# The first stage of a transformer kernel by token tiles instead of by superblocks

**Trace summary.** How to read it: one execution, slowest core, us unless ns; L and a number is a source line. 1 busy time by engine, 2 the same in 40 slices (tenths; PEclk the granted TensorE clock), 3 DMA queues, 4 the chain that set the end, 5 groups by cost and what they waited for, 6 DMA issues and landing times.

```text
span 1269.4 us, 31193 instructions; the slowest of 8 cores (1261.8 to 1269.4 us)
## 1 busy us (share of the span) xinstructions
PE 1203.3 (95%) x12544; PEld 710.7 (56%) x12544; DVE 466.3 (37%) x933; ACT 668.3 (53%) x764; POOL 258.7 (20%) x320
## 2 busy tenths in 40 slices
PE   2788999999999999999999989999999999999997
PEld 1565675867758576675755544444444444444443
DVE  5874233342333333333246737512221221122112
ACT  4766888888888888888876631111211121112111
POOL 2022212132122221220015787401000100000001
PEclk9999999999999999999989989999999999999999
DMA  8764444546454444441032237731443144315401
GB/s 269 231 213 122 150 143 149 187 123 194 114 172 164 134 157 137 157 154 29 9 109 72 70 100 235 249 119 50 150 151 115 50 166 149 100 54 173 153 22 63
DMA packets 70813, 170.03 MB, mean 134 GB/s; under 512 B 24208, under 2 KB 24464, under 8 KB 70672
## 3 DMA queue, kind: packets, MB, share of 16 engines
q1 hardware_dynamic: 70672, 168.04, 41.1%
HBM read 136.55 MB, written 27.26 MB: 129 GB/s over the span
## 4 chain that ended last, share of the span: by engine, by line
PE 90%; DVE 4%; issue 2%; ACT 1%; DMA 1%; SPq 0%; DVEq 0%; POOL 0%; ACTq 0%; POOLq 0%
PE ps L732 26%; PE ps L561 14%; PE ps L754 12%; PE ps L605 11%; PE ps L636 11%; PE ps L551 9%; PE ps L646 4%; DVE bst_sb L839 1%; DMA xt<-x 1%; PE ps L717 1%; PE ps L531 1%; DVE rg L922 1%; PE ps L656 0%; ACT xn L775 0%; ACT pt L797 0%
## 5 line engine op out<-in xcount | busy, mean ns | idle before, releaser
L797 ACT ACTIVATE pt<-ps 128x1024 bf16<-128x1024 f32 x576 | 528.9, 974 | 112.8 <-PE ps L605 101.6
L732 PE MATMUL ps<-x2t,gu 128*128 128x512 bf16 x1536 | 336.8, 381 | 0.2 <-DVE x2t L954 0.2
L732 PEld LDWEIGHTS ps<-x2t,gu 128*128 128x128 bf16 x1536 | 150.3, 98 | 180.4 <-issue 3.6
L816 ACT ACTIVATE sil<-ps 128x512 bf16<-128x512 f32 x96 | 57.3, 597 | 294.3 <-PE ps L732 294.3
L636 PEld LDWEIGHTS ps<-vg,pt 128*128 128x128 bf16 x4352 | 168.9, 98 | 65.1 <-issue 34.2
L561 PE MATMUL ps<-xatt,wsl 128*128 128x512 bf16 x768 | 195.4, 384 | 4.8 <-DVE kt L862 3.8
L636 PE MATMUL ps<-vg,pt 128*128 128x65 bf16 x4352 | 186.2, 194 | 13.9 <-DVE on L926 9.6
L605 PE MATMUL ps<-qt,kt 64*128 64x256 bf16 (+1 forms) x2304 | 171.3, 267 | 5.0 <-ACT gates_sb L785 1.9
L1010 DVE TENSOR_TENSOR hT<-sil,ps 128x512 bf16<-128x512 bf16 x96 | 66.0, 688 | 253.4 <-ACT sil L816 253.4
L754 PE MATMUL ps<-wd,hT 128*128 128x512 bf16 x720 | 156.1, 379 | 0.0
L551 PE MATMUL ps<-wsl,xatt 128*128 128x128 bf16 x2048 | 133.8, 219 | 0.3 <-DVE vg L868 0.3
(11 more groups left out here) (56 smaller groups left out, 626.2 us busy)
## 6 DMA issues: line engine op xcount, KB each, us to landing
gu<-gub SPq DMA_DIRECT2D x96, 512.0 KB, 3.3
xt<-x SPq DMA_DIRECT2D x32, 512.0 KB, 6.5
stage<-wqkv SPq DMA_DIRECT2D x24, 512.0 KB, 5.1
stage<-wgate SPq DMA_DIRECT2D x24, 512.0 KB, 6.0
stage<-wup SPq DMA_DIRECT2D x24, 512.0 KB, 6.1
gub<-wbf SPq DMA_DIRECT2D x48, 256.0 KB, 5.9
stage<-wdown SPq DMA_DIRECT2D x24, 512.0 KB, 6.1
rowbuf<-x SPq DMA_DIRECT2D x16, 512.0 KB, 3.7
```

Of the source, the lines that this page charges most:

```text
L732: m = t.matmul(ps[:, 2 * (n % 2) + w, :], gu[:, n % 4, w, dc, :], x2t[:, c, dc, :], start=(dc == 0), stop=(dc == DC - 1))
L797: a.activation(out=dst, in_=src, func=AF.Exp, scale=0.125)._wait_ge(qk_ok, tile + 1).then_inc(exp_ok, 1)
L816: a.activation(out=sil[:, n % 2, :], in_=ps[:, 2 * (n % 2), :], func=AF.Silu, scale=DEQ).then_inc(silu_ok, 1)
```

**Starting point.**

| | us |
|---|---|
| median of 3 runs (1271.02 to 1398.5) | 1271.3 |
| the profiled execution | 1270.95 |
| its span on the slowest core | 1269.4 |
| TensorE (PE) busy | 1203.3 (95%) |
| ScalarE (ACT) busy | 668.3 (53%) |
| VectorE (DVE) busy | 466.3 (37%) |
| GpSimd (POOL) busy | 258.7 (20%) |

**Task.**

```python
x = tokens                                   # (4, 4096, 1024) f32
h = layernorm(x)                             # first stage from here ...
r = h * rsqrt(mean(h*h) + eps) * norm_w
q = r @ Wq;  k, v = split(r @ Wkv)           # 16 heads of 64
gates = sigmoid(r @ Wg)                      # ... to here (head pair 0 of q, k, v)
a = causal_softmax(q k^T / 8) v * gates
x = x + layernorm(a @ Wout)
h = layernorm(x)                             # FFN weights are int8 values in int32
f = (silu(h @ wg.T / 127) * (h @ wu.T / 127)) @ wd.T / 127
x = x + layernorm(f)
```

**Change tried.** Statistics are taken for single tiles (the first four) and pairs of tiles. GpSimd works out scale and shift of each such group with a power of -1/2, between its conversions of weights; the square root, the reciprocal and the product on ScalarE and VectorE are gone. ScalarE copies three tiles of four from PSUM, VectorE the fourth. Projections follow the transposes six to nine tiles behind, in chunks between the transposes of single tiles; VectorE evacuates them five tiles later. Weights are loaded between x tiles, k's first; the masks come after all x tiles. A dummy exponential stands first on ScalarE. The first scores no longer wait for every projection: the last q piece comes behind them, and VectorE's sigmoid of the gates behind the first masks.

```diff
-WUNITS = [("w", 0, k) for k in range(3)] + [("wg",)]
+WUNITS = [("w", 0, k) for k in (1, 2, 0)] + [("wg",)]
...
+STAT_GROUPS = [(t, 1) for t in range(4)] + [(t, 2) for t in range(4, NTILE, 2)]
+ACT_COPIES = [t for t in range(NTILE) if t % 4 != 2]
+DVE_COPIES = [t for t in range(NTILE) if t % 4 == 2]
...
+def chunks_after(t):
+
+    s, k = divmod(t - 6, 4)
+    if s < 0 or s >= NSB:
+        return []
+    if k == 0:
+        return [("k", s, 0), ("k", s, 1)]
+    if k == 1:
+        return [("v", s, 0)]
+    if k == 2:
+        return [("v", s, 1), ("gate", s, 0)]
+    return [("q", s // 2, 0), ("q", s // 2, 1)] if s % 2 else []
...
-            sp.dma_start(out=xt[:, 0, :], in_=x_tile(0)).then_inc(x_ld[0], 16)
-            sp.dma_start(out=normw[:], in_=normw_in).then_inc(const_in, 16)
-            sp.dma_start(out=masks[:], in_=masks_in).then_inc(const_in, 16)
+            for t in range(2):
+                sp.dma_start(out=xt[:, t, :], in_=x_tile(t)).then_inc(x_ld[t], 16)
             sp.dma_start(out=identb[:], in_=identb_in).then_inc(const_in, 16)
-            for t in range(1, 4):
+            for t in range(2, 4):
                 sp.dma_start(out=xt[:, t, :], in_=x_tile(t)).then_inc(x_ld[t], 16)
-            for u in range(3):
-                load_unit(u)
+            sp.dma_start(out=normw[:], in_=normw_in).then_inc(norm_in, 16)
+            load_unit(0)
             for t in range(4, NTILE):
                 if t >= 8:
                     sp.wait_ge(xn_ok, t - 7)
                 sp.dma_start(out=xt[:, t % 8, :], in_=x_tile(t)).then_inc(x_ld[t % 8], 16)
-                if t == 7:
+                if t == 5:
+                    load_unit(1)
+                elif t == 7:
+                    load_unit(2)
                     load_unit(3)
+            sp.dma_start(out=masks[:], in_=masks_in).then_inc(mask_in, 16)
...
+            def first_scales(gi, chain):
+                t, n = STAT_GROUPS[gi]
+                a, b = t % 8, t % 8 + n
+                p.wait_ge(stats_ok, gi + 1)
+                p.tensor_scalar(vr[:, a:b], mv[:, a:b, 1], 1.0 + EPS_R, EPS_R * EPS_L,
+                                ALU.mult, ALU.add)
+                p.tensor_scalar(nmx[:, a:b], mv[:, a:b, 0], -1.0, None,
+                                ALU.mult).then_inc(pool_chain, 1)
+                p.wait_ge(pool_chain, chain + 1)
+                if t >= 8:
+                    p.wait_ge(xn_ok, t + n - 8)
+                p.tensor_tensor(rs[:, a:b], vr[:, a:b],
+                                minus_half[:, 0:1].broadcast_to([128, n]),
+                                ALU.pow).then_inc(pool_chain, 1)
+                p.wait_ge(pool_chain, chain + 2)
+                p.tensor_tensor(nmr[:, a:b], nmx[:, a:b], rs[:, a:b],
+                                ALU.mult).then_inc(rs_ok, 1)
+                return chain + 2
+
+            groups_before = {0: range(4), 1: (4,), 2: (5,),
+                             4: range(6, len(STAT_GROUPS))}
...
             for u, what in enumerate(WUNITS):
+                for gi in groups_before.get(u, ()):
+                    chain = first_scales(gi, chain)
+                if u == 0:
+                    p.wait_ge(norm_in, 16)
                 p.wait_ge(w_ld[u % 3], 16 * (u // 3 + 1))
...
-            for s in range(NSB + 1):
-                if s < NSB:
-                    for k in range(4):
-                        transposes(4 * s + k)
-                if s >= 1:
-                    t.wait_ge(xatt_even, 2 * s)
-                    t.wait_ge(xatt_odd, 2 * s)
-                    for n, (kind, p) in enumerate(PIECES_FIRST):
-                        if (p if kind != "q" else 2 * p + 1) == s - 1:
-                            project(0, n, 0)
-                            project(0, n, 1)
-                    gate_tiles(s - 1)
...
+            for tile in range(NTILE):
+                transposes(tile)
+                for kind, p, half in chunks_after(tile):
+                    first_chunk(kind, p, half)
...
+            for tile in range(NTILE, NTILE + 5):
+                for kind, p, half in chunks_after(tile):
+                    first_chunk(kind, p, half)
             scores(0)
+            for kind, p, half in chunks_after(NTILE + 5):
+                first_chunk(kind, p, half)
             for b in range(NBATCH):
                 if b + 1 < NBATCH:
                     scores(b + 1)
...
+            a.wait_ge(dve_chain, 1)
+            a.activation(out=warm[:, 0:1], in_=eps[:, 2:3], func=AF.Exp, scale=0.0)
...
+            for t in range(NTILE + 2):
+                if t < NTILE:
+                    a.wait_ge(rs_ok, group_of_tile(t) + 1)
                     if t >= 4:
                         a.wait_ge(tp_ok, t - 3)
                     a.activation(out=xn[:, t % 4, :], in_=xt[:, t % 8, :], func=AF.Identity,
...
+                if t - 2 in ACT_COPIES:
+                    copy_tile(t - 2)
...
+            def behind(t):
+                if t - 4 in DVE_COPIES:
+                    copy_tile(t - 4)
+                for kind, p, half in chunks_after(t - 5):
+                    if kind != "gate" and half == 1:
+                        evacuate(0, first_index(kind, p))
+
+            for gi, (t0, n) in enumerate(STAT_GROUPS):
+                chain = tile_stats(gi, chain)
+                tile_means(gi, chain)
+                for t in range(t0, t0 + n):
+                    behind(t)
+            for t in range(NTILE, NTILE + 11):
+                behind(t)
+            v.wait_ge(mask_in, 16)
...
             for b in range(NBATCH):
                 if slot_of(b):
                     apply_masks(b)
+                if b == 0:
+                    v.wait_ge(gate_exp, 1)
+                    v.tensor_scalar(gflat, gflat, 1.0, None, ALU.add).then_inc(dve_chain, 1)
+                    chain += 1
+                    v.wait_ge(dve_chain, chain)
+                    v.reciprocal(gflat, gflat).then_inc(gate_ok, 1)
+                    v.wait_ge(gate_ok, 1)
```

More of the change, by code:

```diff
@@ L64, with first_index, group_of_tile @@
 NFIRST_UNITS = 7
+STAT_GROUPS = [(t, 1) for t in range(4)] + [(t, 2) for t in range(4, NTILE, 2)]
+ACT_COPIES = [t for t in range(NTILE) if t % 4 != 2]
+DVE_COPIES = [t for t in range(NTILE) if t % 4 == 2]
+def first_index(kind, p):
+    return PIECES_FIRST.index((kind, p))
+def group_of_tile(t):
+    return t if t < 4 else 4 + (t - 4) // 2
+def chunks_after(t):
[9 more added lines that the diff above has]
+    return [("q", s // 2, 0), ("q", s // 2, 1)] if s % 2 else []
 ROWS_BY_SLOT = ((), (), (), (2, 3), (4, 5), (6, 7, 8, 9), (10, 11, 12, 13), ())
@@ L147, in build_program @@
         const_in = sem("const_in")
+        norm_in = sem("norm_in")
+        mask_in = sem("mask_in")
         x_ld = [sem(f"x_ld{k}") for k in range(8)]
         stats_ok = sem("stats_ok")
-        sd_ok = sem("sd_ok")
         rs_ok = sem("rs_ok")
@@ L153, in build_program @@
         tp_ok = sem("tp_ok")
-        xatt_even = sem("xatt_even")
-        xatt_odd = sem("xatt_odd")
+        xatt_dve = sem("xatt_dve")
+        xatt_act = sem("xatt_act")
         dve_chain = sem("dve_chain")
@@ L198, in build_program @@
         bst = sb(top, "bst_sb", [128, 8, 6], F32)
[L199 to L202, removed]
+        mv = sb(top, "mv_sb", [128, 8, 2], F32)
+        vr = sb(top, "vr_sb", [128, 8], F32)
+        nmx = sb(top, "nmx_sb", [128, 8], F32)
+        rs = sb(top, "rs_sb", [128, 8], F32)
+        nmr = sb(top, "nmr_sb", [128, 8], F32)
+        warm = sb(top, "warm_sb", [128, 4], F32)
         bst2 = sb(top, "bst2_sb", [128, 2, 2, 6], F32)
@@ L285, in piece_bank @@
         def piece_bank(g, n):
-            return 5 if g == 0 and n % 2 else 7
+            return 5 if g == 0 and n % 2 == 0 else 7
         @block.sync
@@ L432, in pool_program @@
             p.memset(vg[:, 1, :, 64:130:65], 1.0).then_inc(ones_ok, 1)
-            p.wait_ge(const_in, 48)
+            def first_scales(gi, chain):
[18 more added lines that the diff above has]
+                             4: range(6, len(STAT_GROUPS))}
+            chain = 0
             for u, what in enumerate(WUNITS):
+                for gi in groups_before.get(u, ()):
+                    chain = first_scales(gi, chain)
+                if u == 0:
+                    p.wait_ge(norm_in, 16)
                 p.wait_ge(w_ld[u % 3], 16 * (u // 3 + 1))
@@ L490, in normalized @@
                 return chain
-            chain = 0
             for i in range(NOWN - 2):
@@ L521, in pe_program, with wait_copied @@
         def pe_program(t):
+            def wait_copied(tile):
+                if tile in DVE_COPIES:
+                    t.wait_ge(xatt_dve, DVE_COPIES.index(tile) + 1)
+                else:
+                    t.wait_ge(xatt_act, ACT_COPIES.index(tile) + 1)
             def transposes(tile):
@@ L524, in transposes @@
                 if tile >= 4:
[L525 to L528, removed]
+                    wait_copied(tile - 4)
                 bank = tp_bank(tile)
```

(82 more changed lines are left out.)

**After the run.** Change in run time: -1.4%.

The kernel takes 1255.36 us (median of 4 runs, 1253.95 to 1257.76) against 1272.15 us (median of 4) of the kernel before: ratio 0.986, 95% interval 0.9842 to 0.9877. A few runs of this study had one die at a lower clock; the ratios leave them out and the medians do not, which moves a median by 1.1 us at most.

What follows compares the result with a forecast made beforehand. A three-engine handshake per superblock was taken to bound the first stage. Last statistics near 77 us plus 7 put first scores at 84 instead of 101.34; 17 gained, about 1.7 returned: 1271.3 - 15 gives 1256 us, range 1248 to 1267.

Steps and rivals of the forecast that it cites:

- A handshake between three engines, once per superblock, sets the pace.: First stage before the change: no engine is full; TensorE waits 31.8 us for normalized tiles, VectorE 6.3 for the square root.
- The first transposes start at 28.62 us.: First stage before the change: statistics of all four tiles and the square root come before the first normalization, delaying transposes.
- VectorE's 62 us of work, a tenth of gaps, last statistics near 77 us.: First stage: VectorE's 39.3 us statistics, 5.5 copies, 17 means and evacuations; starting near 10 us, last statistics done near 77.
- TensorE keeps up; one normalization and the last pieces add about 7 us.: End of first stage: four tiles' transposes take 1.80 us; normalization, transposes, copy, last k, v and gate pieces add 7.
- 1.3 us of the gain is the table load of the exponential.: First stage: of the 17 us gained at the first scores, 1.3 is the exponential's table load.
- 1.7 us come back for the q piece, after that everything runs as before.: Behind the first scores: the moved q piece costs about 1.7 us; the rest runs as before, 15 us earlier.
- The rival, a ring of engines that stalls per tile, with first scores at 110 us and 1280 us in all.: First stage: GpSimd's scales behind weight waits and late copies make an in-order five-engine ring; stage 110 us; no separate chance.

**Why the time came out as it did.**

The forecast was 1256 us, range 1248 to 1267; measured 1255.36. The total and the place of the gain were right, the total partly by luck: two terms of the sum missed by 6 to 7 us each and cancelled, and the reason given for the slow pace named the wrong part of the handshake.

**Main cause.** Tiles are released for normalization in pairs (the first four singly) instead of in fours, and GpSimd makes the scales, so that the release costs VectorE nothing. With nothing changed in the new kernel but that GpSimd worked out scales for four tiles at once (and converted two weights a little earlier or later), it took 1270.12 us, 4 us less than the kernel before in runs beside it (1274.03) instead of the 17 us gained, and 13.2 of the 17.5 us at the first scores were gone: about three quarters of the gain, though VectorE's operations were the same. On the profiled cores VectorE had the means of the 12th tile only 0.9 us later, but needed 49.2 us instead of 38.0 from there to the last statistics, with 37.2 and 36.3 us of work in them. VectorE is one queue with statistics, copies and evacuations in it. With the late release the v piece that it must evacuate is not there when its turn comes (a 3.03 us wait in the timeline of VectorE in that run), and the statistics of the next tiles stand behind that wait; with pairs it finds its inputs ready. The Trainium skill states, in "PSUM — Partial Sum Buffer", section "Engine vs sequencer instructions", that the queues of ScalarE, VectorE and GpSimd are strictly first in, first out; the timeline agrees, for the next statistics, which show no wait of their own, start only behind the late evacuation, at 50.37 us.

**"A handshake between three engines, once per superblock, sets the pace."** Half right. It is the grain of the handshake, not the engine that works out the square root: with everything by fours but the power on GpSimd the kernel took 1268.57 us, and with the square root back on ScalarE at the same grain 1269.38 us. Yet the finer grain didn't pay without the power on GpSimd: single tiles and pairs with the square root on ScalarE took 1278.33 us, more than before, as VectorE then waited 21.8 us for square roots that stood behind ScalarE's normalizations and copies. The two parts gain together what neither gains alone.

**"The first transposes start at 28.62 us."** Misread, though the sum doesn't use it. The chain of waits shows the second four tiles there; the first 32 transposes of the kernel before started at 20.07 us (start, length, line, operation, idle time before). In the new kernel the first transposes start at 9.71 us.

```profile
20.07 4.41 PE L531 MATMUL ps<-identb_sb,xn 128*128 128x128 bf16 x32 [20.07 <-ACT xn L775]
```

**"VectorE's 62 us of work, a tenth of gaps, last statistics near 77 us."** Mis-sized: 70.07 us (means at 69.79, 0.28 long), and by its own terms the sum is nearer 78 than 77. The statistics began at 4.92 us rather than near 10, and part of the 62 us stands behind the last statistics: VectorE was busy 54.0 us up to them and 5.5 us from them to the first scores. The gaps were larger than a tenth, 11.2 us, but 9.2 of them lay before 30.29 us, while x arrived; after that VectorE had no wait for data until the last statistics were done. That its load then paces the stage held: with eight copies given back to it, 5.1 us of work, the last statistics came 4.55 us later and the first scores 3.6 us (the kernel took 1258.57 us).

**"TensorE keeps up; one normalization and the last pieces add about 7 us."** Mis-sized the other way: from the last statistics to the first scores it took 13.0 us (70.07 to 83.05). TensorE did not keep up: from 63.41 us on the chain of waits is TensorE without a break, working off projections that stand six to nine tiles behind. The forecast weighed only its transposes (1.80 us for four tiles, 22.2 us for all in the new kernel); projections and gates took it another 46.4 us up to 87 us (25.4, 16.6 and 4.4). So first scores at 84 were forecast and 83.05 measured, by two misses that cancel.

**"1.3 us of the gain is the table load of the exponential."** A load of 1283 ns is gone, and it is the removed square root that saves it. With the dummy exponential taken out and the gates' exponential ahead of the first scores, ScalarE still had one load in the stage, before its first normalization at 8.39 us. The Trainium skill states, in "ScalarE activation tables: per-element evaluation and per-set limits", section "What a function is on this engine", that two functions in different sets are one load of 1283 ns apart and two functions in one set need no switch; the traces agree (two loads of 1283 ns before, one without the square root). What the load was worth was not measured alone: before, it stood at 99.52 us, last but one ahead of the first scores, while in the new kernel the first scores no longer wait for the exponential of the gates at all.

**"1.7 us come back for the q piece, after that everything runs as before."** Too small: from the first scores to the end 2.6 us came back on the mean of the cores, 3.0 us between the slowest cores. Most of it is there by the first weighted sum, which started 6.0 us behind the first scores before and 8.3 us after; with the whole end of the stage put back it was 6.1 us, so the new order is what costs it. Not forecast was that TensorE also waits 1.3 us for a copy of k that VectorE starts only behind the gates' reciprocal; how the loss divides between this wait and the q piece (1.85 us) was not shown. With the end put back the first weighted sum started at 92.2 us instead of 91.9 and the kernel took 1256.86 us, a difference within the ranges of the runs: the first scores that come ahead of the last q piece gained nothing that lasts.

**The rival, a ring of engines that stalls per tile, with first scores at 110 us and 1280 us in all.** It did not occur in the new kernel. A milder stall of such a ring, once per four tiles, is what the kernels with scales by fours showed (first scores at 94.7 and 96.7 us); nearest to it in size came single tiles and pairs with the square root back on ScalarE (105.7 us, 1278.33 us).

**Left open.** The order of the loads and TensorE's order of chunks were not undone alone. Both stayed as in the new kernel in the runs with scales by fours, which lost most of the gain, so they are not enough without the early release. How much of the loss by fours is a lower clock of TensorE was not separated either.

**What to carry to other kernels.**

Where an engine's queue holds both the first and the last step of a loop through other engines, compare two times: from the step that starts the loop to the result's return, and the work that the queue has in between. When the first is longer, the queue waits and everything behind it too; releasing work in smaller groups shortens it without removing an instruction. Then count what a release costs the busiest engine: here the finer grain paid only because an engine with idle time makes the release.

**What the runs showed that was not expected.**

GpSimd's power took 562 ns for one column of 128 rows, 708 ns for two, and 1038 ns for four: about 0.16 us a column on top of about 0.4 (an estimate from these three), so the larger group delays its first tile by the power as well.

TensorE's clock fell behind long waits. Before, the granted clock was below full in each stretch of 10 us from 50 to 90 us, with waits of TensorE for normalized tiles of 2.76 us at 56.63 and again at 76.63 us; after, it was full from 31 us to the first scores, and the longest wait of TensorE in that time was 1.65 us. (Up to about 30 us the rows of both kernels give 1.00, which doesn't fit the work: eight transposes took 1.01 us at 9.71 us in the new kernel and 0.61 us at 32.80.) The windows of before and then of after (window, length, busy time of PE, PEld, DVE, ACT, POOL with instructions, granted clock, DMA share, GB/s):

```profile
50.00:60.00 10.00, 6.50 (x80) 4.95 (x79) 9.11 (x21) 6.25 (x8) 0.00 (x0) 0.86 0.61 181
60.00:70.00 10.00, 9.98 (x105) 6.89 (x106) 7.56 (x18) 7.44 (x8) 0.00 (x0) 0.80 0.81 241
```

```profile
50.00:60.00 10.00, 9.93 (x140) 7.46 (x138) 9.48 (x22) 9.49 (x11) 3.47 (x11) 1.00 1.00 288
60.00:70.00 10.00, 8.35 (x119) 6.59 (x116) 9.48 (x22) 9.60 (x11) 3.08 (x10) 1.00 0.90 281
```

At the lower level (1.2 instead of 2.4 GHz) work takes nearly twice the time: in the run with only the scales by four, 16 products of v took 1.06 us at 42.70 and 1.91 us at 47.74, after TensorE had waited 3.19 us for a normalized tile (granted clock 0.98 from 43 to 46 us, 0.50 from 46 to 50). So a late release costs TensorE twice, by the wait and by the slower work behind it, which makes the next evacuation later still. How much of the lost three quarters is the clock's was not separated.
